# x in 64 transfers of one chunk with a semaphore each in place of 1.6 MB blocks, and the masks in three pieces

## The edit

x arrives in 64 transfers of one chunk (4 users, 400 KB, contiguous in memory), into a ring of 32 chunks of the same total size; each slot has a semaphore, and a slot is filled again when the 4 users of its chunk are pooled. The masks come in three transfers, after chunks 4, 8 and 12, and their penalties are made by three operations, each ahead of the first group that needs it.

```diff
--- before.py
+++ after.py
@@ -15,8 +15,7 @@
 PAIR = 2
 CHUNKS = USERS // CHUNK
 BLOCK = 16
-BLOCKS = USERS // BLOCK
-XBUF = 8
+XBUF = 32
 WBUF = 4
 WIDE = 3
 
@@ -26,6 +25,11 @@
 GROUPS = len(SIZES)
 GROUP_MAX = 8
 BATCH = 4
+
+
+MASK_PIECES = ((0, 3), (3, 7), (7, GROUPS))
+MASK_STARTS = tuple(first for first, _ in MASK_PIECES)
+MASK_AFTER = (4, 8, 12)
 
 
 PARTS = 3
@@ -147,7 +151,7 @@
         valid_i = sb("valid_i", [128, GROUPS, L], int32)
         penalty = sb("penalty", [128, GROUPS, L])
 
-        xs = sb("xs", [128, XBUF, BLOCK, L])
+        xs = sb("xs", [128, XBUF, CHUNK, L])
         wx = sb("wx", [128, WBUF, CHUNK, H1])
         wx_raw = sb("wx_raw", [128, 2, CHUNK, H1])
         t1 = sb("t1", [128, 2, CHUNK, L])
@@ -166,8 +170,8 @@
         bank = [ctx.enter_context(nc.psum_tensor(f"bank{i}", [128, 512], fp32)) for i in range(8)]
         z1_ps, z2_ps, wide_ps, score_ps = bank[0:2], bank[2:4], bank[4:7], bank[7]
 
-        in_early, in_later, in_mask = sem("in_early"), sem("in_later"), sem("in_mask")
-        x_first = [sem(f"x_first{c}") for c in range(BLOCK // CHUNK)]
+        in_early, in_later = sem("in_early"), sem("in_later")
+        in_mask = [sem(f"in_mask{p}") for p in range(len(MASK_PIECES))]
         x_in = [sem(f"x_in{k}") for k in range(XBUF)]
         zeroed = sem("zeroed")
         warmed = sem("warmed")
@@ -203,36 +207,29 @@
         block = ctx.enter_context(nc.Block())
 
         def x_of(u):
-            return xs[:, (u // BLOCK) % XBUF, u % BLOCK, :]
-
-        def wait_x(eng, i):
-
-            b, c = divmod(i, BLOCK // CHUNK)
-            if b == 0:
-                eng.wait_ge(x_first[c], 16)
-            elif c == 0:
-                eng.wait_ge(x_in[b % XBUF], 16 * (b // XBUF + (1 if b % XBUF else 0)))
+            return xs[:, (u // CHUNK) % XBUF, u % CHUNK, :]
 
         @block.sync
         def _(sp):
             sp.dma_start(early_sb[:, :], early).then_inc(in_early, 16)
-            for c in range(BLOCK // CHUNK):
-                if c == 1:
-                    sp.dma_start(later_sb[:, :], later).then_inc(in_later, 16)
-                sp.dma_start(xs[:, 0, c * CHUNK:(c + 1) * CHUNK, :].rearrange("d u l -> d (u l)"),
-                             xT[0, :, c * CHUNK * L:(c + 1) * CHUNK * L]).then_inc(x_first[c], 16)
-
-            def load_x(b):
-                sp.dma_start(xs[:, b % XBUF, :, :].rearrange("d u l -> d (u l)"), xT[b, :, :]).then_inc(x_in[b % XBUF], 16)
-
-            load_x(1)
-            sp.dma_start(valid_i[:, :, :].rearrange("p g l -> p (g l)"), masks).then_inc(in_mask, 16)
-            for b in range(2, XBUF):
-                load_x(b)
-            for b in range(XBUF, BLOCKS):
-
-                sp.wait_ge(pooled, (b - XBUF + 1) * BLOCK)
-                load_x(b)
+
+            def load_x(i):
+                if i >= XBUF:
+
+                    sp.wait_ge(pooled, (i - XBUF + 1) * CHUNK)
+                sp.dma_start(xs[:, i % XBUF, :, :].rearrange("d u l -> d (u l)"), xT[i, :, :]).then_inc(x_in[i % XBUF], 16)
+
+            def load_masks(p):
+                first, end = MASK_PIECES[p]
+                sp.dma_start(valid_i[:, first:end, :].rearrange("p g l -> p (g l)"),
+                             masks[:, first * L:end * L]).then_inc(in_mask[p], 16)
+
+            load_x(0)
+            sp.dma_start(later_sb[:, :], later).then_inc(in_later, 16)
+            for i in range(1, CHUNKS):
+                load_x(i)
+                if i in MASK_AFTER:
+                    load_masks(MASK_AFTER.index(i))
 
             most = USERS - BLOCK
             sp.wait_ge(pooled, most)
@@ -331,13 +328,18 @@
             nc.vector.tensor_copy(user_sel[:, :, :],
                                   user_rows.rearrange("p (u a) -> p u a", a=1).broadcast_to([128, GROUP_MAX * CHUNK, TILE])
                                   ).then_inc(user_sel_set, 1)
-            dve.wait_ge(in_mask, 16)
-            nc.vector.tensor_scalar(penalty[:, :, :], valid_i[:, :, :], 0, PENALTY, ALU.is_equal, ALU.mult).then_inc(penalty_set, 1)
-            dve.wait_ge(penalty_set, 1)
+
+            def set_penalty(p):
+
+                first, end = MASK_PIECES[p]
+                dve.wait_ge(in_mask[p], 16)
+                nc.vector.tensor_scalar(penalty[:, first:end, :], valid_i[:, first:end, :], 0, PENALTY,
+                                        ALU.is_equal, ALU.mult).then_inc(penalty_set, 1)
 
             def find_top(g):
 
                 dve.wait_ge(score_mm, (FIRST[g] + SIZES[g]) // BATCH)
+                dve.wait_ge(penalty_set, max(p for p in range(len(MASK_PIECES)) if MASK_PIECES[p][0] <= g) + 1)
                 if g >= 1:
 
                     dve.wait_ge(e_done, g)
@@ -376,6 +378,8 @@
                     pool_pair(2 * k)
                 g = group_at(i, SECOND_LAG + 1)
                 if g is not None:
+                    if g in MASK_STARTS:
+                        set_penalty(MASK_STARTS.index(g))
                     find_top(g)
                 if k is not None:
                     pool_pair(2 * k + 1)
@@ -389,7 +393,7 @@
 
             def first_layer(i):
 
-                wait_x(pe, i)
+                pe.wait_ge(x_in[i % XBUF], 16 * (i // XBUF + 1))
                 if i >= 1:
                     pe.wait_ge(wx_ready, i)
                 for j in range(CHUNK):
@@ -537,7 +541,7 @@
 
     given = {name: np.asarray(a) for name, a in inputs.items()}
     queries = given["r_queries"].reshape(CORES, USERS, D)
-    behaviors = given["r_user_behaviors"].reshape(CORES, BLOCKS, BLOCK * L, D)
+    behaviors = given["r_user_behaviors"].reshape(CORES, CHUNKS, CHUNK * L, D)
     masks = given["r_masks"].reshape(CORES, CHUNKS, CHUNK, L)
     w1 = given["L0_rec_w1"].reshape(4, D, H1).transpose(1, 0, 2).reshape(D, 4 * H1)
     w2, b2, w3, b3 = (given[f"L0_rec_{n}"] for n in ("w2", "b2", "w3", "b3"))
```

## The program it belongs to

```python
q = jnp.broadcast_to(queries[:, None, :], (B, L, twoD))          # L = 200, twoD = 128
feats = jnp.concatenate([q, x, q - x, q * x], axis=-1)           # x = user_behaviors, 2048 x 200 x 128
h = sigmoid(jnp.einsum('blf,fh->blh', feats, w1) + b1)           # 80 units
h = sigmoid(jnp.einsum('blh,hk->blk', h, w2) + b2)               # 40 units
scores = jnp.einsum('blk,ko->blo', h, w3) + b3
scores = jnp.where(valid, scores, NEG_LARGE)                     # valid = masks != 0
return jnp.sum(softmax(scores, axis=1) * x, axis=1)
```

## Where the time went without the edit

| what | value |
|---|---|
| time, median of 3 (lowest to highest) | 200.62 us (199.49 to 202.27) |
| the profiled execution: its own time | 200.94 us |
| its span, slowest core | 198.9 us (cores 193.4 to 198.9) |
| busy TensorE matmul / ScalarE / VectorE / GpSimd | 163.5 / 123.0 / 117.8 / 98.2 us |
| granted TensorE clock, mean of the slowest core | 0.949 of full |
| moved by DMA | 28.68 MB |
| chain of waits, by engine | PE 64%, DVE 19%, issue 11%, ACT 2%, DMA 2% |

### Its profile

One profiled execution on the slowest core, in us unless ns is written; L12 is line 12 of the kernel. 1 busy time (PEld: TensorE's weight loads), 2 busy tenths in 40 slices (PEclk: granted clock), 3 DMA queues, 4 the chain that ended last, 5 costly groups with the idle time before them and its releaser, 6 DMA issues.

```text
span 198.9 us, 9331 instructions; the slowest of 8 cores (193.4 to 198.9 us)
## 1 busy us (share of the span) xinstructions
PE 163.5 (82%) x3880; PEld 123.3 (62%) x3880; DVE 117.8 (59%) x612; ACT 123.0 (62%) x344; POOL 98.2 (49%) x130
## 2 busy tenths in 40 slices
PE   0669677558996899989849999499999999999393
PEld 0447457536675688969739668377776779787131
DVE  4350256263424256695526856096669696969996
ACT  2059578163697387787646778078778787876100
POOL 1947548060587266666636667247666666400000
PEclk9999999996999699999999999889999999999955
DMA  5999999999727002618440358107100000000000
GB/s 132 258 324 325 343 330 323 338 335 348 285 80 252 6 3 57 279 22 307 157 186 3 119 217 301 37 0 263 78 3 3 3 5 5 3 3 3 2 28 2
DMA packets 3497, 28.68 MB, mean 144 GB/s; under 512 B 512, under 2 KB 640, under 8 KB 1408
## 3 DMA queue, kind: packets, MB, share of 16 engines
q1 hardware_dynamic: 3456, 28.09, 42.2%
HBM read 27.96 MB, written 0.13 MB: 141 GB/s over the span
## 4 chain that ended last, share of the span: by engine, by line
PE 64%; DVE 19%; issue 11%; ACT 2%; DMA 2%; ACTq 0%; DVEq 0%
PE bank L404 30%; PE bank L422 20%; PE bank L455 8%; DVE xs L369 7%; PE bank L438 6%; DVE part L352 3%; DVE rest L354 3%; DMA early_sb<-in_early 2%; DVE masked L344 1%; DVE part L357 1%; DVE parts L362 1%; DVE wx L315 1%; ACT e L300 1%; ACT t L291 1%; DVE e_recip L350 1%
## 5 line engine op out<-in xcount | busy, mean ns | idle before, releaser
L291 ACT ACTIVATE t<-bank,bias 128x200 f32<-128x200 f32 x256 | 88.8, 429 | 30.6 <-PE bank L404 21.2
L369 DVE SCALAR_TENSOR_TENSOR xs<-xs,bank 128x200 f32<-128x200 f32 x256 | 79.3, 358 | 40.1 <-PE bank L455 39.9
L404 PE MATMUL bank<-xs,wx 128*32 128x200 f32 (+1 forms) x1536 | 89.5, 348 | 13.7 <-DVE wx L315 6.9
L262 POOL TENSOR_TENSOR wx<-wx_raw,w_xbc 128x320 f32<-128x320 f32 x63 | 54.9, 872 | 69.8 <-PE bank L404 69.3
L422 PE MATMUL bank<-t,w_all 128*9 128x200 f32 (+1 forms) x1024 | 64.1, 342 | 10.7 <-issue 10.7
L404 PEld LDWEIGHTS bank<-xs,wx 128*32 128x32 f32 (+1 forms) x1536 | 55.8, 109 | 27.3 <-issue 16.1
L455 PE MATMUL bank<-parts,user_sel 128*32 128x200 bf16 x1024 | 56.6, 264 | 7.8 <-DVE xs L369 3.2
L455 PEld LDWEIGHTS bank<-parts,user_sel 128*32 128x32 bf16 x1024 | 34.4, 99 | 24.1 <-issue 10.7
L252 POOL TENSOR_TENSOR wx_raw<-early_sb 128x320 f32<-128x320 f32 x63 | 45.7, 725 | 3.8 <-DMA early_sb<-in_early 3.8
L422 PEld LDWEIGHTS bank<-t,w_all 128*9 128x9 f32 (+1 forms) x1024 | 35.2, 103 | 17.8 <-issue 12.5
L279 ACT ACTIVATE t<-bank 128x400 f32<-128x400 f32 x64 | 32.7, 511 | 11.7 <-PE bank L422 11.3
(11 more groups left out here) (25 smaller groups left out, 15.2 us busy)
## 6 DMA issues: line engine op xcount, KB each, us to landing
xs<-in_xT SPq DMA_DIRECT2D x15, 1600.0 KB, 11.9
xs<-in_xT SPq DMA_DIRECT2D x4, 400.0 KB, 8.1
valid_i<-in_masks SPq DMA_DIRECT2D x1, 1100.0 KB, 18.0
later_sb<-in_later SPq DMA_DIRECT2D x1, 316.5 KB, 6.6
early_sb<-in_early SPq DMA_DIRECT2D x1, 288.0 KB, 3.4
out<-pooled_sb SPq DMA_DIRECT2D x1, 120.0 KB, 1.7
out<-pooled_sb SPq DMA_DIRECT2D x1, 8.0 KB, 1.4
```

What stands on the lines that cost most here:

```text
L262: nc.gpsimd.tensor_tensor(wx[:, i % WBUF, :, :], wx_raw[:, i % 2, :, :], w_xbc[:, :].rearrange("p (a h) -> p a h", a=1).broadcast_to([128, ...
L291: last = nc.scalar.activation(t1[:, i % 2, j, :], z1_ps[n][:, m * L:(m + 1) * L], ACT.Tanh, bias=bias1[:, j, i:i + 1], scale=0.5)
L369: nc.vector.scalar_tensor_tensor(x_of(u), x_of(u), 1.0, wide_ps[q % WIDE][:, m * L:(m + 1) * L], ALU.mult, ALU.mult, accum_out=pooled_sb[: ...
L404: last = nc.tensor.matmul(z1_ps[n][at:at + units, m * L:(m + 1) * L], wx[:, i % WBUF, j, h:h + units], x_of(i * CHUNK + j), start=True, st ...
```

## On the chip

Run time went down by 4.2%.

The changed kernel takes 192.89 us (median of 4, 191.83 to 194.60) against 201.11 us for the kernel before in the same session: the ratio is 0.9581, with a 95% interval of 0.9522 to 0.9640. It is faster by 4.2%. Some executions of any kernel here run with a lower clock on one die; medians in this document can contain them, ratios do not, so the ratios are what is compared.

A forecast was written before the change was run, and what follows sets the result against it. The prediction took TensorE to bound the kernel from about 66 us on. Stalls, clock and the first 57 us, against penalties and transfer issues, were summed as 200.6 less about 6 us: 194.5 us, range 188 to 202 us.

The forecast's parts named there:

- the penalties: Counted against the change: two more penalty operations, 0.5 us each and mostly hidden.
- x was never what TensorE lacked: TensorE's x input: blocks lie far ahead of their use, so x data is not what it lacks.
- the unnamed waits beside x transfers: TensorE stands still in seven places for 0.8 to 3.2 us, read as instruction fetches stuck behind x packets.
- all the long ones: TensorE's long waits named only "issue": all were said to lie where x transfers are moving.
- The stalls after 57 us: Four TensorE stalls, 9 us, should shrink to at most a burst each: 4 to 6 us back.
- The clock behind the stalls: The granted clock falls behind TensorE's stalls; 1 to 2 us of it should come back.
- The step that failed: First 57 us, where the x queue stays full: only 1 to 2 us of gain expected.
- The rival: After 57 us some 20 fetches stall 0.8 us each, 16 us for 9, ending near 205 us; slower by over 2%: 0.09.
- The masks were counted as worth nothing: VectorE's mask wait of 9.8 us ended before the first scores needed it, so it gives nothing.

## Review

### Why the prediction was right, and where it was not

The main cause of the gain: x transfers after the first 57 us come one chunk (400 KB) at a time as users are pooled, instead of in bursts of 1.6 MB, and fetches of TensorE's instructions no longer stand behind a burst. TensorE's stalls without any named wait, after 57 us, fell from 7.4 to 1.6 us in the mean of the 8 cores. With the chunk transfers kept but released four at a time, these stalls were 7.6 us and the kernel was as slow as before (ratio 1.0037). With the old blocks and rows, each block loaded in four transfers over every fourth partition as users are pooled, they were 0.8 us and the ratio was 0.9583, the changed kernel's. So the paced release is enough, and without it the smaller transfers give nothing. It needs transfers over the whole width of SBUF: paced loads of 400 KB to 32 neighbouring partitions left 5.9 us of stalls (ratio 0.9861, 0.9627 to 1.0096) with rows of 12.8 KB and 6.9 us (0.9947) with rows of 3.2 KB. That the stalls are instruction fetches is shown by their places, all 62 of 0.8 us or more at multiples of about 124 matmuls and each ending 1.2 to 1.6 us after an instruction packet; that the backlog of x makes them is shown by the runs.

- The time. The forecast was 194.5 us (188 to 202); 192.89 us was measured. The forecast gain was 6 us, the measured 8.2. The forecast's own terms (4 to 6 us of stalls, 1 to 2 us of clock, 1 to 2 us in the first 57 us, less a little for the penalties) add up to 6 to 10 us, and it took the low end without a reason. That the measured gain lies near the middle of them is in part luck, as one term gave nothing.
- That x was never what TensorE lacked, and that the unnamed waits beside x transfers were the cost: right. The reading that all the long ones lie where x is moving was loose: in the stall from 124.1 to 127.0 us hardly any x was moved any more (0.33 MB from 123.9 to 127.1 us). The delay arises before the stall, while the fetch waits behind the burst. Loading x later, never more than 8 chunks ahead, made the kernel faster still (185.04 us, ratio 0.9144).
- The stalls after 57 us should give back 4 to 6 us: they gave 5.8. One of 2.6 us is left on the slowest core, from 55.5 to 58.1 us, where the full queue of the start ends.
- The clock behind the stalls should give 1 to 2 us: about 1.2 us after 57 us, from the granted clock of the stretch 57 to 170 us (0.980 to 0.991). The first 57 us take about 0.7 us of it back (0.970 to 0.958), so 0.5 us is left.
- The step that failed: 1 to 2 us were also expected in the first 57 us, though the queue stays full there; the forecast names no reason, and what the change alters for x there is only the size of a transfer and its row per partition, 3.2 KB in place of 12.8. The stalls there are 8.8 us before and 8.9 us after. No effect of row length shows in either part: what counts is how much x is queued, and there the queue is as full as it was. Loading x with a lead of 8 chunks took 6.8 of those 8.9 us away.
- The rival, that small transfers flowing all the time would make each of some 20 fetches stall 0.8 us: did not come. On average a core has 2.1 unnamed waits of any length after 57 us, against 5.0 before. A fetch that meets 400 KB is mostly hidden. An estimate from the traces says why: TensorE has 4.8 us of work between two fetches, and a fetch with nothing before it takes about 3.2 us (0.8 us to its packet, 1.0 us for the packet, 1.4 us until TensorE can go on), which leaves 1.6 us. At the 330 GB/s of the full queue 400 KB take 1.2 us, 1.6 MB about 5 us.
- The masks were counted as worth nothing, since the first scores came after them: the changed kernel with the masks in one transfer has the same ratio, 0.9583 (0.9468 to 0.9698). The three penalty operations took 2.0 us in all against 1.3 us for the one. The transfers for x and masks rose from 20 to 67, by 47 where the forecast counted 40, on an idle engine.

Of the 7.6 us by which the mean span fell, 5.8 us of waits and about 0.5 us of clock are accounted for; 1.3 us is not, and each kernel has one profile only.

### What to carry to other kernels

Where TensorE is the bound and its program is long, look for idle time inside a group of matmuls that waits for no semaphore, and put it beside the DMA traffic: prefetching as early and as fast as possible can cost more than it hides. Load at the pace of use with a lead of some chunks, in transfers that reach the whole width of SBUF, and keep the queue from filling; here pacing the start and the rest together was worth 8.6%, though not a byte less was moved. When one edit for an experiment changes two things (pacing and the partitions of a transfer), its middle result says little until each is tried alone.

### What the runs showed of the hardware that was not expected

- Transfers of 400 KB to 32 neighbouring partitions hold up TensorE's fetches even when paced: 5.9 us (rows of 12.8 KB) and 6.9 us (rows of 3.2 KB) of stalls after 57 us, against 0.8 and 1.6 us for transfers that reach over all of SBUF's partitions. The median landing was 5.1 against 4.1 us at the same rows. How a fetch is held up inside a DMA engine was not tried and stays open.
- The length of a row, 3.2 or 12.8 KB, made no difference to the stalls that stands out of their scatter, neither with a full queue (8.9 and 8.8 us before 57 us) nor with bursts (7.6 and 7.4 us after).
- Behind each place where it passed from one packet of instructions to the next, TensorE had about one packet's worth in hand, 4.8 us of work: a packet that began 3.4 us or more after that place came too late (56 stalls, median 5.0 us).
- A stall costs more than itself: in the first 57 us, taking 6.8 us of stalls away shortened the mean span by 8.0 us, and in the stretch 30 to 57 us the granted clock rose from 0.92 to full in the mean of the 8 cores. How much of the difference is the clock was not tried.
